# A decoder layer in one kernel: the retention root parted 24 and 8 columns, GpSimd's operations and a layer norm reordered

### Which function is being tuned?

```python
x = layernorm(x + gated_slot_attention(x))          # part a; 4 heads, 64 slots
x = layernorm(x + retention(x, ctx))                # part b; 16 heads of 16
x = layernorm(x + gelu(x @ w1 + b1) @ w2 + b2)      # feed-forward, 256 -> 1024 -> 256

# in part a: softmax over the 64 slots, then an RMS norm of each head
p = softmax(logits)
o = o * rsqrt(mean(o * o) + 1e-5) * g_norm_w        # then @ Wo
# in part b, per head:
ret = (q k^T * decay) v
ret = (ret - mean(ret)) / sqrt(var(ret) + 1e-5)
out = (ret * silu(x @ g_w.T + g_b)) @ out_w.T + out_b
```

### What does the change do?

The root of the retention's 32 variances, on GpSimd, was done as 16 and 16 columns and is now 24 and 8; epsilon is added by VectorE. The sums of the squares come ahead of the second swish on VectorE, the squares ahead of the second tanh on ScalarE. GpSimd waits for the shifted logits before the subtraction of the gates, and for the turned queries before that of the inputs. Its addition of a bias comes after the root of part a. ScalarE applies the layer norm ahead of a copy of transposed keys. Behind the loop one feed-forward block is ahead of the transposes of x1.

```diff
--- before.py
+++ after.py
@@ -82,7 +82,7 @@
     Parity = sb("Parity", [P, 2])
     StateMask = sb("StateMask", [P, KK, P])
     Half = sb("Half", [P, NC * HB])
-    One, Eps, EpsB = (sb(n, [P, 1]) for n in ("One", "Eps", "EpsB"))
+    One, Eps = (sb(n, [P, 1]) for n in ("One", "Eps"))
     RVmean = sb("RVmean", [P, KK * HB])
     Sink = sb("Sink", [P, 1])
 
@@ -141,6 +141,7 @@
     LAST_UNITS, LAST_SCORES = ((0, 1, 2), (3, 4, 5), (6, 7)), (4, 5, 6)
     Sb = [work_c[:, (7 + n) * PACK:(8 + n) * PACK] for n in range(3)] + [work_b[:, 7 * PACK:8 * PACK]]
     rsq = gz
+    EARLY = 24
     rvar, rr = sb("rvar", [P, NC * HB]), sb("rr", [P, NC * HB])
     rnm, rgT = sb("rnm", [P, PACK]), split_tile("rgT")
     rg = rnm
@@ -206,7 +207,7 @@
     s_Stp, s_St = sem("state_psum"), sem("state")
     s_Sbp, s_Sb, s_ret = sem("ret_scores_psum"), sem("ret_scores"), sem("ret_group_summed")
     s_retT, s_retTp = sem("ret_feature_major"), sem("ret_token_psum")
-    s_rsq, s_rvar, s_rr0, s_rr, s_rnm, s_rg = sem("ret_sq"), sem("ret_var"), sem("ret_var_eps"), sem("ret_rstd"), sem("ret_normed"), sem("ret_gated")
+    s_rsq, s_rvar, s_rr0, s_rr, s_rnm, s_rg = sem("ret_sq"), sem("ret_var"), sem("ret_sq_summed"), sem("ret_rstd"), sem("ret_normed"), sem("ret_gated")
     s_rgTp, s_rgT, s_Y2p, s_yB = sem("rgT_psum"), sem("rgT"), sem("Y2_psum"), sem("yB")
     s_bnB, s_mvB, s_rsB, s_x2, s_x2k = sem("bnB"), sem("mvB"), sem("rsB"), sem("x2"), sem("x2_kept")
     s_vb2 = sem("varB_eps")
@@ -776,8 +777,8 @@
             b_kxT(i, 6)
             ffn_up(0, 2)
             ffn_down(0, 0)
+            ffn_up(0, 3)
             b_x1T(i)
-            ffn_up(0, 3)
             b_q(i)
             b_gate(i)
             b_state(i)
@@ -1039,10 +1040,11 @@
                     a_next(a)
                 if p is not None:
                     p_split(p)
+                if b is not None:
+                    a_x1(b)
                 if a is not None:
                     a_kbT(a)
                 if b is not None:
-                    a_x1(b)
                     b_x1T(b)
                     b_v(b)
                 if second:
@@ -1086,11 +1088,12 @@
                     b_retT(b)
                 if p is not None:
                     p_tanh(p, 6, s_qp, s_thq, s_k, p)
-                    p_tanh(p, 5, s_kp, s_thk, s_q, p + 1)
                 if late:
                     b_v(a, 0)
                 if b is not None:
                     b_square(b, 4)
+                if p is not None:
+                    p_tanh(p, 5, s_kp, s_thk, s_q, p + 1)
                 if a is not None:
                     a_onT(a)
                 if p is not None:
@@ -1202,7 +1205,7 @@
                 v.scalar_tensor_tensor(dst[:], th[:], 1.0, bank[b][:], ALU.add, ALU.mult).then_inc(done, 1)
 
 
-            for tile, value in ((Hv, 0.0), (Half, -0.5), (One, 1.0), (Eps, EPS), (EpsB, EB * EPS)):
+            for tile, value in ((Hv, 0.0), (Half, -0.5), (One, 1.0), (Eps, EPS)):
                 dve.memset(tile[:], value).then_inc(s_half, 1)
             split_lower(xTp2[1][:], xT[0], xTp2[0][:], s_xph, 1, s_xpl)
             split_lower(Wq2[1][:], Wq, Wq2[0][:], s_pwh, 1, s_pwl)
@@ -1336,8 +1339,10 @@
 
             def b_norm(i):
                 dve.wait_ge(s_rsq, i + 1)
-                after(dve, s_rr0, i)
-                v.tensor_reduce(rvar[:], heads(rsq[:], HB), AX.X, ALU.add).then_inc(s_rvar, 1)
+                after(dve, s_rr, 2 * i)
+                v.tensor_reduce(rvar[:], heads(rsq[:], HB), AX.X, ALU.add).then_inc(s_rr0, 1)
+                dve.wait_ge(s_rr0, i + 1)
+                v.tensor_scalar(rvar[:], rvar[:], EB * EPS, None, ALU.add).then_inc(s_rvar, 1)
 
             def b_normed(i, b=4):
                 dve.wait_ge(s_rr, 2 * i + 2)
@@ -1460,7 +1465,8 @@
                     a_normed(a)
                 if p is not None:
                     p_swish(p, 6, s_thq, qTs, s_q)
-                    p_swish(p, 5, s_thk, kTs, s_k)
+                if b is not None and not late:
+                    b_norm(b)
                 if late:
                     b_rope(a, bank[5], s_bkp, kc, ks, 1, s_kcs, s_kxTp, s_Stp)
                 if a is not None:
@@ -1469,7 +1475,9 @@
                     b_rope_sum(a, s_kcs, kx, kc, ks, s_kx)
                     lower(0, 0)
                     a_residual(a, 7)
-                if b is not None:
+                if p is not None:
+                    p_swish(p, 5, s_thk, kTs, s_k)
+                if late:
                     b_norm(b)
                 if p is not None:
                     a_keys(p)
@@ -1623,12 +1631,10 @@
             def b_norm(i):
                 pool.wait_ge(s_rvar, i + 1)
                 after(pool, s_rnm, i)
-                g.tensor_tensor(rr[:], rvar[:], EpsB[:].to_broadcast([P, NC * HB]), ALU.add).then_inc(s_rr0, 1)
-                pool.wait_ge(s_rr0, i + 1)
-                g.tensor_tensor(rr[:, 0:HB], rr[:, 0:HB], Half[:, 0:HB], ALU.pow).then_inc(s_rr, 1)
+                g.tensor_tensor(rr[:, 0:EARLY], rvar[:, 0:EARLY], Half[:, 0:EARLY], ALU.pow).then_inc(s_rr, 1)
 
             def b_norm2(i):
-                g.tensor_tensor(rr[:, HB:], rr[:, HB:], Half[:, HB:], ALU.pow).then_inc(s_rr, 1)
+                g.tensor_tensor(rr[:, EARLY:], rvar[:, EARLY:], Half[:, EARLY:], ALU.pow).then_inc(s_rr, 1)
 
             def b_gated(i):
                 pool.wait_ge(s_rnm, i + 1)
@@ -1667,8 +1673,14 @@
                     if isinstance(p, int):
                         pool.wait_ge(s_ln, p + 1)
                         pool.wait_ge(s_mz, p + 1)
+                    if not second:
+                        pool.wait_ge(s_lc, a + 1)
+                        pool.nop(nofuse=True)
                     f_kept(p)
                 if p is not None:
+                    if not second:
+                        pool.wait_ge(s_qx, b + 1)
+                        pool.nop(nofuse=True)
                     split_lower(xTp2[1], xTp, xTp2[0], s_xph, p + 1, s_xpl)
                 if a is not None:
                     split_lower(cT2[1], cT, cT2[0], s_cTh, a + 1, s_cTl)
@@ -1678,10 +1690,10 @@
                     residual_rows(0)
                 if c is not None:
                     b_rstd(c)
+                if a is not None:
+                    a_norm(a)
                 if b is not None:
                     b_bias(b)
-                if a is not None:
-                    a_norm(a)
                 if late:
                     a_rstd(a)
                 if b is not None:
@@ -1690,7 +1702,7 @@
             g.memset(Vp[:], 0.0).then_inc(s_Vp0, 1)
             pool.wait_ge(s_w_d, 16)
             g.tensor_copy(DecayWr[:], DecayW[:]).then_inc(s_dw, 1)
-            pool.wait_ge(s_half, 5)
+            pool.wait_ge(s_half, 4)
             split_lower(xTp2[1], xTp, xTp2[0], s_xph, 2, s_xpl)
             pool.wait_ge(s_ln, 2)
             pool.wait_ge(s_mz, 2)
```

### Where does the old version spend its time?

How to read it: one execution, slowest core, us unless ns; L and a number is a source line. 1 busy time by engine, 2 the same in 40 slices (tenths; PEclk the granted TensorE clock), 3 DMA queues, 4 the chain that set the end, 5 groups by cost and what they waited for, 6 DMA issues and landing times.

```text
span 387.9 us, 8913 instructions
## 1 busy us (share of the span) xinstructions
PE 373.0 (96%) x3382; PEld 334.6 (86%) x3382; DVE 292.8 (75%) x562; ACT 220.7 (57%) x399; POOL 168.3 (43%) x145
## 2 busy tenths in 40 slices
PE   8999998999999999999999999999899999999994
PEld 6889896888998899899889889988788889989893
DVE  4586898789789968968987887898767467483645
ACT  4998579546356454555644556484456365373540
POOL 2023123394565459247555734836251174240303
PEclk9999999999999999999999999999999999999999
DMA  6757010110001001000000102200000001001011
GB/s 227 220 164 273 28 56 2 29 54 2 3 27 54 0 27 54 0 26 18 37 0 27 54 0 86 79 2 2 0 3 2 0 2 54 3 11 45 1 56 54
DMA packets 9320, 17.25 MB, mean 44 GB/s; under 512 B 1360, under 2 KB 3792, under 8 KB 8912
## 3 DMA queue, kind: packets, MB, share of 16 engines
q1 hardware_dynamic: 9296, 16.92, 13.1%
HBM read 14.82 MB, written 2.10 MB: 44 GB/s over the span
## 4 chain that ended last, share of the span: by engine, by line
PE 55%; POOL 12%; issue 11%; DVE 11%; ACT 9%; POOLq 0%; DVEq 0%; ACTq 0%
PE bank L486 12%; PE bank L639 11%; PE bank L646 10%; PE bank L426 5%; POOL rr L1631 4%; PE bank L571 4%; POOL rn L1606 3%; PE bank L344 3%; DVE work_c L1335 2%; PE bank L588 2%; POOL x1b L1621 2%; ACT x L909 1%; DVE work_a L1283 1%; POOL rsA L1610 1%; PE bank L477 1%
## 5 line engine op out<-in xcount | busy, mean ns | idle before, releaser
L1145 ACT ACTIVATE hid<-bank,B 128x512 f32<-128x512 f32 x32 | 22.0, 688 | 29.9 <-PE bank L639 29.7
L1335 DVE TENSOR_TENSOR work_c<-bank,Mask 128x512 f32<-128x512 f32 x48 | 30.3, 684 | 9.8 <-PE bank L571 9.7
L646 PE MATMUL bank<-W2h,hidh 128*128 128x256 f32 x128 | 36.4, 284 | 0.1
L646 PE MATMUL bank<-W2l,hidh 128*128 128x256 f32 x128 | 35.9, 280 | 0.0
L646 PE MATMUL bank<-W2h,hidl 128*128 128x256 f32 x128 | 35.8, 280 | 0.0
L1187 DVE TENSOR_TENSOR hidl<-hid,hidh 128x512 fp32r<-128x512 f32 x32 | 22.5, 719 | 16.8 <-ACT hidh L1147 16.8
L1601 POOL TENSOR_TENSOR cTl<-cT,cTh 128x512 fp32r<-128x512 f32 x8 | 10.3, 1284 | 42.4 <-ACT cTh L829 42.4
L639 PE MATMUL bank<-x2Th,W1h 128*128 128x512 f32 x64 | 25.8, 404 | 0.0
L646 PEld LDWEIGHTS bank<-W2h,hidh 128*128 128x128 f32 x128 | 24.1, 188 | 1.8 <-issue 0.9
L909 ACT ACTIVATE x<-x1b,nmB,rsB 128x256 f32<-128x256 f32 x16 | 8.7, 593 | 29.4 <-POOL nmB L1613 29.4
L639 PE MATMUL bank<-x2Tl,W1h 128*128 128x512 f32 x64 | 25.1, 393 | 0.0
(11 more groups left out here) (243 smaller groups left out, 1351.0 us busy)
## 6 DMA issues: line engine op xcount, KB each, us to landing
work_c<-in_x_feat SPq DMA_DIRECT2D x8, 256.0 KB, 3.2
cT<-in_c_feat SPq DMA_DIRECT2D x8, 256.0 KB, 2.9
xres<-in_x_tok SPq DMA_DIRECT2D x8, 256.0 KB, 2.6
W<-in_w SPq DMA_DIRECT2D x2, 1024.0 KB, 6.3
xTp<-in_x_feat SPq DMA_DIRECT2D x7, 256.0 KB, 2.6
out_rows<-xo SPq DMA_DIRECT2D x3, 512.0 KB, 2.7
work_b<-in_rope SPq DMA_DIRECT2D x1, 1024.0 KB, 5.6
out_rows<-xo SPq DMA_DIRECT2D x4, 128.0 KB, 1.9
```

The lines of the kernel that those rows point to most:

```text
L646: last = mm(down_out(n, t), h[:, f % HR, t * P:(t + 1) * P], w, start=f == 0 and m == 0 and (t % 2 == 0 or not whole), stop=f == NF - 1 an ...
L1145: activation(hid[:, f % HR, :], bank[up_bank(n, f)][:], ACT.Gelu, bias=B1[:, f:f + 1]).then_inc(s_h, 1)
L1335: v.tensor_tensor(quarters(Sb[n % RS], 4), quarters(bank[banks[n % len(banks)]][:], 4), causal_four, ALU.mult).then_inc(s_Sb, 1)
```

### What were the times without the change?

| | |
|---|---|
| time, median of 3 | 389.0 us (388.95 to 389.14) |
| the profiled execution, time / span | 389.75 us / 387.9 us |
| busy: TensorE, VectorE, ScalarE, GpSimd | 373.0, 292.8, 220.7, 168.3 us |
| one step of the loop (143.75 to 177.00), length | 33.25 us |
| busy in it: TensorE, VectorE, ScalarE, GpSimd | 32.82, 27.75, 17.99, 18.97 us |
| the feed-forward rest, 310 to 388 us: TensorE busy | 72.36 us |

### Did it help?

Change in run time: -0.59%.

The changed kernel takes 387.11 us (median of 13 runs, 385.47 to 387.93) against 389.0 us (13 runs, 388.47 to 389.63). The ratio is 0.9941, with a 95% interval of 0.9928 to 0.9953: about 0.6% faster.

What follows compares the result with a forecast made beforehand. TensorE was taken to set the pace in mid-kernel. Gains of 1.3 us in five loop steps, about 0.4 us before and 0.7 us behind made 2.4 us off, hence 386.6 us, between 384.2 and 388.7 us.

Steps and rivals of the forecast that it cites:

- the gain of the loop: Five loop steps: 0.65 us gained less a new wait of 0.4 us, net 0.25 us each, 1.3 us in all.
- The two waits that go: Each loop step: TensorE's late starts of x1's transposes (0.3 us) and query projection (nearer 0.35 us) go, gaining 0.65 us.
- The new wait: Each loop step: TensorE's output projection waits 0.4 us for VectorE's second swish, put behind the sum, epsilon and onTl.
- GpSimd's moves: Loop: later subtractions may shorten the logits' shift, but TensorE still waits for ScalarE's masked copies of the queries; counted as nothing.
- The step ahead of the loop and the one behind: Outside the five loop steps: about 0.4 us gained before them and 0.7 us behind, where there is no second swish.
- The moved feed-forward block: Behind the loop: feed-forward matmuls put ahead of the last transposes only move a wait; no gain was counted.
- The way to the other side: Loop: the new wait comes to 0.9 us a step and eats both gains, giving 390.3 us; slower had chance 0.08.

### Why was the prediction right or wrong?

**The main cause.** The kernel became faster because GpSimd's root of the retention no longer holds up the loop. Begun earlier and parted 24 and 8, with the layer norm ahead of the copy, it takes 0.58 us from each of five steps (33.22 to 32.64 us), 2.9 us in all. Each of the three parts is needed. With the root parted 16 and 16 again the step was 33.13 us, with the sums of the squares back behind the second swish 32.93 us, with the layer norm behind the copy 32.98 us. All three kernels took 388.5 to 388.8 us, against 389.0 us before, though their loops were 0.4, 1.5 and 1.2 us shorter than before. With the sums late the stretch behind the loop was 0.7 us longer (145.1 against 144.4 us); for the other two it is open where the rest of their gain goes.

**What the median loses again.** 10 of 18 executions of the changed kernel are some 2.1 us longer than the other 8, so the median is 387.1 and not 385.7 us. In the one of them that was traced, 1.3 us come from TensorE's clock, which falls to the level of 1.2 GHz behind the loop, and 0.75 us from a later start. Of the other nine, four show the lower mean clock (0.991) and five don't tell.

**The time, 386.6 us forecast, 387.11 us measured.** The total was close, partly by luck: 2.4 us were forecast and 1.9 us measured, but the gain of the loop was put at 1.3 us and was 2.9, and the loss behind the loop in the long executions wasn't foreseen. The two errors have opposite signs.

**The two waits that go.** It was said that TensorE's transposes of x1 and its query projection would gain 0.65 us a step. They gained 0.31 and 0.43, 0.74 us. The root of 24 columns was put at 4.4 us and took 4.17. Against the first scores of part a, the root starts 2.7 us earlier (2.2 forecast) and is whole 1.6 us earlier (1.8), and the layer norm starts 0.75 us earlier (0.8). Half of this last was put down to the earlier root; with the norm behind the copy none of it is left, so the root alone doesn't bring it.

**The new wait.** It was said that the output projection would wait 0.4 us for VectorE's second swish, which now stands behind the sums. It waits 0.44 us, and with the old order of sums and swish it didn't wait at all. This step held.

**GpSimd's moves.** This is the step that failed in the loop. It was said that a shorter shift of the logits would bring TensorE nothing, as it would still wait for ScalarE's masked copies of the queries, and the term was put at nothing. The transposes of the weights and of the queries came 0.19 us sooner. But neither is it owed to the moves: with them undone the step was 32.58 us, and the same place took 0.89 instead of 0.97 us. With the root parted 16 and 16 and the moves kept it took 0.98 us, against 1.16 before the change. As these runs read, either the earlier whole root or the moves free the shift from the overlap (1.20 us before, 0.87 without the moves, 0.69 with them), and the second of them adds nothing, while the decayed weights then take 0.97 instead of 0.68 us. The step gained 0.33 us more than the 0.25 forecast: 0.19 here, 0.09 at the two waits, less 0.04 at the new one, and some 0.1 us spread over starts too close to call.

**The step ahead of the loop and the one behind.** Gains of 0.4 and 0.7 us were said. The step ahead became 0.2 us longer. The wait at x1's transposes there fell by 0.4 us, but the output projection waits 0.2 us more for the second swish, and TensorE's matmuls behind the transposes of the masked scores begin 0.97 us behind them where it was 0.51 us (from 47.31 to 48.28 us); all kernels with epsilon on VectorE show this last wait, and its cause is open. From the last step on the gain was 0.4 us in the short execution. So the first gain didn't come, and the second was sized too large.

**The moved feed-forward block.** It was said that it only moves a wait. In its length that is right: with the block back in its old place the stretch to the end was 143.95 instead of 144.01 us. But where the wait stands seems to matter to the clock, and this wasn't seen. With the block moved, TensorE waits 0.2 us, does four transposes, and waits 1.41 us; in the traced long execution the granted clock is 0.50 for over 3 us soon after, and 1.4 us are lost there. With the block back, six runs gave 385.25 to 386.74 us, and in the one traced the clock stayed at 1.00 behind a wait of 1.6 us. A mean granted clock of 0.991 or 0.992 stands in 10 of 53 executions with the block moved and in none of 44 with it in its old place. So the place of the block is the likely cause, though 38 of these 44 are of the kernel before, which differs in more; why the place counts is open. Whether the later start (0.75 us) in the long execution belongs with the clock isn't shown either, though none of the 18 times would fit the later start alone.

**The way to the other side.** As the strongest way to a slower kernel a new wait of 0.9 us a step was named. It was 0.44 us. ScalarE's second tanh was ready at 171.2 us, before the swish's turn on VectorE at 172.3, so nothing beyond the new order held it up.

### What carries over to other kernels?

When a slow helper's work is in two parts around a short urgent operation, size the first part so that it ends before the urgent one can start, and fills the gap: here 24 columns were free where 16 left 2.4 us unused. Start and parting belong together; with one part missing 0.1 to 0.3 us of the 0.58 us a step was left. Before a block is put where the engine seems idle, ask whether it shortens a wait or only moves it, and time enough executions: here the best times stayed the same, but 10 of 18 executions were some 2 us longer with the wait moved, and none of 6 with it in its old place. A wait that keeps two engines out of each other's memory operations can put the overlap on the next operation; look at both.

### What did the runs show of the hardware?

- GpSimd's power on 128 rows took 1.64, 2.91 and 4.17 us for 8, 16 and 24 columns. An estimate from these is 0.16 us a column and 0.38 us for the operation; with the sums late, one operation of 24 columns took 4.57 us.
- VectorE's shift of the logits (128x512) took 0.69 us alone and 1.20 us beside GpSimd's subtraction of the gates.
- The granted clock fell to 0.50 for over 3 us in one of two traced executions of the same kernel, behind waits of 0.2 and 1.41 us, and matmuls of 256 columns then came 0.21 instead of 0.12 us apart. A wait of 1.6 us elsewhere had no such effect in the traced execution. The mean granted clock was 0.991 or 0.992 in 10 of 53 executions with the feed-forward block moved and 0.996 or more in all 44 with it in its old place.
